# PE turns, scales and shifts the first feature chunk of batches 0 to 13 with diagonal matrices

**Profile.** How to read it: one execution, slowest core, us unless ns; L and a number is a source line. 1 busy time by engine, 2 the same in 40 slices (tenths; PEclk the granted TensorE clock), 3 DMA queues, 4 the chain that set the end, 5 groups by cost and what they waited for, 6 DMA issues and landing times.

```text
span 439.4 us, 6737 instructions
## 1 busy us (share of the span) xinstructions
PE 399.4 (91%) x1896; PEld 334.1 (76%) x1896; DVE 357.8 (81%) x844; ACT 239.3 (54%) x486; POOL 127.5 (29%) x164
## 2 busy tenths in 40 slices
PE   8999999999999999999999999999999998545640
PEld 8887888888888888888888888888888877444540
DVE  3788698787878787878787878787878978999995
ACT  5536254545454545454545454545454328899994
POOL 0040434040404040404040404040400016999950
PEclk9999999999999999999999999999999999998885
DMA  7920743525252525252525252525252519999997
GB/s 295 373 99 1 263 160 154 191 96 191 95 191 95 191 95 191 95 191 95 191 95 191 95 191 95 191 95 191 95 191 95 207 81 362 374 402 425 426 405 284
DMA packets 13389, 85.10 MB, mean 194 GB/s; under 512 B 1728, under 2 KB 1728, under 8 KB 3520
## 3 DMA queue, kind: packets, MB, share of 16 engines
q1 hardware_dynamic: 11072, 68.18, 40.5%
q0 software_dynamic: 2304, 16.78, 10.6%
HBM read 68.18 MB, written 16.78 MB: 193 GB/s over the span
## 4 chain that ended last, share of the span: by engine, by line
PE 81%; DVE 12%; issue 2%; DMA 1%; ACT 1%; POOL 1%; POOLq 0%; DVEq 0%; SPq 0%
PE bank L849 26%; PE bank L850 26%; PE bank L851 26%; DVE arena L812 6%; DVE arena L827 5%; DMA arena<-adj_t_dram 1%; PE bank L997 1%; PE bank L943 1%; DVE alo L524 1%; POOL arena L328 0%; PE bank L856 0%; DVE xlo L524 0%; ACT arena L458 0%; ACT router_rows L491 0%; DVE row_stats L820 0%
## 5 line engine op out<-in xcount | busy, mean ns | idle before, releaser
L849 PE MATMUL bank<-ahi,xhi 128*128 128x512 f32 x256 | 101.2, 395 | 0.5 <-DVE alo L524 0.5
L850 PE MATMUL bank<-alo,xhi 128*128 128x512 f32 x256 | 99.8, 390 | 0.0
L851 PE MATMUL bank<-ahi,xlo 128*128 128x512 f32 x256 | 99.6, 389 | 0.0
L849 PE MATMUL bank<-thi,whi 128*128 128x512 f32 x240 | 93.5, 389 | 0.0
L850 PE MATMUL bank<-tlo,whi 128*128 128x512 f32 x240 | 93.4, 389 | 0.0
L851 PE MATMUL bank<-thi,wlo 128*128 128x512 f32 x240 | 93.4, 389 | 0.0
L272 POOL DMA_DIRECT2D arena<-w_dram x16 | 9.2, 575 | 264.7 <-issue 264.7
L394 ACT ACTIVATE thi<-bank 128x512 fp32r<-128x512 f32 x64 | 37.7, 597 | 78.9 <-PE bank L851 78.3
L524 DVE TENSOR_TENSOR xlo<-arena,xhi 128x512 fp32r<-128x512 f32 x64 | 42.4, 718 | 27.7 <-ACT xhi L363 22.6
L383 ACT ACTIVATE whi<-arena 128x512 fp32r<-128x512 f32 x60 | 32.9, 620 | 56.5 <-DMA arena<-w_dram 56.5
L563 DVE TENSOR_TENSOR tlo<-bank,thi 128x512 fp32r<-128x512 f32 x64 | 43.5, 688 | 24.0 <-ACT thi L394 24.0
(11 more groups left out here) (109 smaller groups left out, 544.4 us busy)
## 6 DMA issues: line engine op xcount, KB each, us to landing
arena<-x_dram SPq DMA_DIRECT2D x32, 1024.0 KB, 4.9
arena<-w_dram POOLq DMA_DIRECT2D x16, 1024.0 KB, 5.1
arena<-adj_t_dram SPq DMA_DIRECT2D x15, 1024.0 KB, 4.8
out_dram<-arena SPq DMA_DIRECT2D x13, 1024.0 KB, 9.7
out_dram<-arena SPq DMA_DIRECT2D x12, 256.0 KB, 3.2
router_rows<-router_dram SPq DMA_DIRECT2D x1, 1026.0 KB, 11.8
arena<-adj_t_dram SPq DMA_DIRECT2D x2, 512.0 KB, 6.9
gamma_beta<-gamma_beta_dram SPq DMA_DIRECT2D x1, 16.0 KB, 8.6
```

The lines of the kernel that those rows point to most:

```text
L849: nc.tensor.matmul(dst, shi, mhi, start=start, stop=False)
L850: nc.tensor.matmul(dst, shi, mlo, start=False, stop=False)
L851: return nc.tensor.matmul(dst, slo, mhi, start=False, stop=stop)
```

**Old kernel.**

| | us |
|---|---|
| median of 3 runs (lowest to highest) | 441.79 (441.53 to 442.37) |
| profiled execution, own time | 441.32 |
| its span | 439.4 |
| POOL L328, affine chunk 128x512, x56 | 46.8 busy, 848 ns each |
| PE L997, transpose 128x128, x240 | 33.7 busy, 301 ns each |
| DVE busy, share of the span | 357.8, 81% |
| DVE idle at L812 and L827 between 376 and 439.4 us | 0.0 |

**Computes.**

```python
scores = x.mean(axis=1) @ router_w + router_b          # x: (16, 512, 512)
top1 = jnp.argmax(scores, axis=-1)                     # one of 4 experts per batch
support = jnp.einsum('bnh,bhk->bnk', x, expert_w[top1])
out = jnp.einsum('bnm,bmk->bnk', adj, support)
# mean, var: per expert and feature, over all nodes of the batches routed to it
inv = jax.lax.rsqrt(var[top1][:, None, :] + BN_EPS)
y = (out - m) * inv * bn_gamma[top1][:, None, :] + bn_beta[top1][:, None, :]
x = _layernorm(x + relu(y), axis=-1)
```

**Modification.** For positions 2 to 15, the first chunk no longer passes through GpSimd. Two sets of four 128x128 diagonal matrices (a scale and a shift per expert) are built once, the scales by DVE before `last_stats(3)`, the shifts by GpSimd after `spread(1)`. For each of the four node blocks PE does one fp32 matmul of the kept `out` chunk with the scale diagonal of the batch's expert, and one of a matrix of ones with the shift diagonal, added in PSUM. The expert is read into a PE register. GpSimd scales three chunks, PE transposes twelve blocks. The loop of the turns is unrolled, the load of x for p + 6 waits for the turn of p, the warm-up has 12 rounds for 14, and the scratch of dynamic DMA is 8,192 bytes.

```diff
@@ -86,6 +86,7 @@
         racc = sb("router_partial", [P, E])
         ones = sb("ones", [P, P])
         ident = sb("ident", [P, P])
+        diagonal = sb("diagonal", [P, 2, E, P])
         scores = sb("scores", [P, E])
         best = sb("best", [P, 1])
         rank = sb("rank", [P, E])
@@ -148,6 +149,7 @@
         bn_done, half_step, mv_done = sem("bn_done"), sem("half_step"), sem("mv_done")
         coef_step, spread_step = sem("coef_step"), sem("spread_step")
         var_done, std_done = sem("var_done"), sem("std_done")
+        diagonal_done = [sem(f"diagonal_{name}_done") for name in ("scale", "shift")]
         term_step, mean_step, scale_done = sem("term_step"), sem("mean_step"), sem("scale_done")
         coef_done, spread_done = sem("coef_done"), sem("spread_done")
         loaded_row = [sem(f"loaded_row{p}") for p in range(B)]
@@ -238,7 +240,8 @@
 
             for p in range(2, B - AHEAD):
 
-                sp.wait_ge(aff_p, C * (p - 1))
+                sp.wait_ge(aff_p, (C - 1) * (p - 1))
+                sp.wait_ge(turned, C * (p + 1))
                 load_rows(p + AHEAD)
                 store_rows(p - 2)
             for p in range(B - AHEAD - 2, B - BY_CHUNK):
@@ -320,11 +323,15 @@
             spread(0)
             spread(1)
 
+            for e in range(E):
+                nc.gpsimd.tensor_scalar(diagonal[:, 1, e, :], ident[:, :], ab[:, 0, e, 1, 0:1], None,
+                                        ALU.mult).then_inc(diagonal_done[1], 1)
+
             def affine(p):
 
                 q, j = p % 2, order[p]
                 pool.wait_ge(turned, C * (p - 1))
-                for c in range(C):
+                for c in range(1, C):
                     nc.gpsimd.tensor_scalar(slot(RING0 + q, c), slot(OUT0 + j, c), coef(0, c, j), coef(1, c, j),
                                             ALU.mult, ALU.add).then_inc(aff_p, 1)
 
@@ -794,6 +801,11 @@
             variances(0)
             last_stats(2)
             scales(0)
+            dve.wait_ge(scale_done, 1)
+            dve.wait_ge(ident_set, 2)
+            for e in range(E):
+                nc.vector.tensor_scalar(diagonal[:, 0, e, :], ident[:, :], ab[:, 0, e, 0, 0:1], None,
+                                        ALU.mult).then_inc(diagonal_done[0], 1)
             last_stats(3)
             variances(1)
             scales(1)
@@ -975,7 +987,7 @@
                 for n in range(2):
                     for k in range(2):
                         part(n, k)
-                warm_up(14)
+                warm_up(12)
                 pe.wait_ge(aff_v, 1)
                 pe.wait_ge(aff_a, 5)
                 for n in range(C):
@@ -983,18 +995,27 @@
                         mm = part(n, k)
                     mm.then_inc(turned, 1)
 
-            def turn(pair, q, first=False):
-
-                j = pair * 2 + q
-                if first:
+            def turn(p):
+
+                q, j = p % 2, order[p]
+                if p < 2:
                     pe.wait_ge(aff_a, 7)
                 else:
-                    pe.wait_ge(aff_p, C * (j - 1))
+                    if p == 2:
+                        pe.wait_ge(diagonal_done[0], E)
+                        pe.wait_ge(diagonal_done[1], E)
+                    e = pe.value_load(top1[0:1, j:j + 1], min_val=0, max_val=E - 1)
+                    pe.wait_ge(aff_p, (C - 1) * (p - 1))
                 for n in range(C):
-                    if not first:
-                        pe.wait_ge(summed, C * (j - 2) + n + 1)
-                    for k in range(C):
-                        mm = nc.tensor.transpose(bank[C * q + n][:, k * P:(k + 1) * P],
+                    dst, nodes = bank[C * q + n], slice(n * P, (n + 1) * P)
+                    if p >= 2:
+                        pe.wait_ge(summed, C * (p - 2) + n + 1)
+                        nc.tensor.matmul(dst[:, 0:P], slot(OUT0 + j, 0)[:, nodes], diagonal[:, 0, bass.ds(e, 1), :].rearrange("p e f -> p (e f)"),
+                                         start=True, stop=False)
+                        nc.tensor.matmul(dst[:, 0:P], ones[:, :], diagonal[:, 1, bass.ds(e, 1), :].rearrange("p e f -> p (e f)"),
+                                         start=False, stop=True)
+                    for k in range(0 if p < 2 else 1, C):
+                        mm = nc.tensor.transpose(dst[:, k * P:(k + 1) * P],
                                                  arena[:, (RING0 + q) * SLOT + k * N + n * P:][:, 0:P], ident[:, :])
                     mm.then_inc(turned, 1)
 
@@ -1003,10 +1024,8 @@
             pe.wait_ge(ident_set, 2)
             pe.wait_ge(bn_done, C * (B - 1) + 2)
             turn_first()
-            turn(0, 1, first=True)
-            with pe.Fori(1, B // 2) as pair:
-                for q in range(2):
-                    turn(pair, q)
+            for p in range(1, B):
+                turn(p)
 
 
 def kernel(x, adj, L0_gnn_router_w, L0_gnn_router_b, L0_gnn_expert_w, L0_gnn_bn_gamma, L0_gnn_bn_beta):
@@ -1024,7 +1043,7 @@
         "gamma_beta": np.ascontiguousarray(np.stack(
             [np.transpose(np.reshape(v, (E, H // 128, 128)), (2, 0, 1)) for v in (L0_gnn_bn_gamma, L0_gnn_bn_beta)], 1)).reshape(128, -1),
     }
-    nc = bacc.Bacc("TRN2", target_bir_lowering=False, num_devices=1)
+    nc = bacc.Bacc("TRN2", target_bir_lowering=False, num_devices=1, dynamic_dma_scratch_size=8192)
     aps = [nc.dram_tensor(f"{k}_dram", v.shape, mb.dt.float32, kind="ExternalInput").ap() for k, v in layout.items()]
     out = nc.dram_tensor("out_dram", layout["x"].shape, mb.dt.float32, kind="ExternalOutput").ap()
     build(nc, *aps, out)
```

**After the run.** The kernel needs nearly the same time, 0.39% more.

The changed kernel takes 443.69 us (median of 11 runs, 442.46 to 444.36) against 441.73 us before: ratio 1.0039, interval 1.0030 to 1.0048. It is slower by 0.4%, about 2 us. Its times lie in two groups, five at 442.46 to 442.58 us and six at 443.69 to 444.36; the profiled execution (442.52 us, span 440.9) is of the shorter group. In the code and the timelines of this document, lines left out are marked by `...`.

The account below looks back on a forecast made before the run. DVE was taken to set the last stage's pace, with DMA full beside it. Of 2.0 us saved (15 x 0.13), 1.2 us were expected to arrive, so 440.6 us, with a range of 439.2 to 443.8.

Parts of the forecast that it names:

- The step that failed: Last stage, GpSimd: its four diagonals delay its first affine by about as much as the dropped chunk, 848 ns.
- The half clock: Last stage, PE: at clock 0.50, two slowed turns or slow register reads cost some 4 us, 444.5 us; slower 0.23.
- turns of 6.6 us: Last stage, PE: a new turn at granted clock 0.50 would take 6.6 us against a position of 3.95.
- DVE's gain: Last stage, DVE: nearly every position takes about 3.95 us instead of 4.08; 15 x 0.13 = 2.0 us off the path.
- The mechanism: Last stage: GpSimd waits for DVE each time, so its chunks start behind most of the layernorm ones.
- DMA allows only part of it: Last stage: DMA engines run nearly full beside DVE, so 1.2 us of DVE's 2.0 us arrive.
- the last 10.4 us: End of the kernel: DMA engines idle 2.2 us there, some of it the last store's latency; before that full.
- The remaining terms: Last stage: PE's turn costs 3.3 us, fitting 3.95 with little left for the register read; DVE's diagonals fit its 1.4 us pause.

Follow-up runs that it names:

- the split load: Changed kernel with the load of x for positions 8 to 15 cut in two, diagonals built where the change has them: 442.31 us, ratio 1.0012.

**Why the prediction was wrong.**

It forecast 1.2 us faster (440.6 us); the kernel became 2 us slower, 443.69 against 441.73 us. The main cause is a gap in the DMA queue at the start of the last stage. In the kernel before, DMA is full from about 366 to 424 us, with 0.2 us idle between 366 and 384 us. In the changed one it stands idle for 2.7 us there, in the one longer execution that was traced for 4.1 us, and since DMA is then full until about 438 us, all of it arrives at the end: in five traced executions of four kernels with the new turns, whose idle time ran from 0.2 to 4.1 us, the span was 438.2 us plus the idle time, to 0.2 us. Without any gap the changed kernel would so have spanned about 1 us less than the 439.4 us before; the gap of 2.7 us turns that into 440.9, the one of 4.1 us into 442.5.

**The step that failed** is that GpSimd's four diagonals delay its first affine "by about as much as the chunk it drops", that is 0.85 us, so that all starts as before. They took 2.34 us, 0.59 us each, against a mean of 848 ns for 512 columns before. The first affine began at 369.90 us instead of 368.06 and, one chunk shorter, ended at 372.15 instead of 371.08. The sum had also put at nothing, without a reason, what hangs on the first turn: the load of x for position 8 used to wait for the affine (issued at 371.11 us) and now waits for the turn (issued at 375.73 us). The four loads issued before it last until about 374 us, so the queue runs dry. Of the 4.6 us some 2 are the new wait with a turn of the old kind, 1.1 the late affine, and the rest mostly the turn's 3.2 us for 1.96. With those four operations moved to a place where GpSimd is idle, and nothing else, the kernel took 440.72 us, ratio to before 0.9976 (0.9965 to 0.9986), which is the size of the forecast. Its gain has two parts, a smaller gap (1.4 us idle) and a pause of PE that fell from 2.75 to 0.87 us; more on the second below. With the load also cut in two, so that its larger part needn't wait for the turn, the gap closed (0.2 us) and it took 440.34 us, ratio 0.9967. The new wait alone, put into the kernel before, gave 441.90 us, ratio 1.0008 (0.9996 to 1.0021): the load, issued at 373.06 us, was still in time, and it takes the late affine and the longer turn besides to empty the queue. The two faster kernels have the unrolled loop and the smaller scratch of dynamic DMA too, so these don't make the loss.

**The half clock, named as the way to the other side, came, but elsewhere.** The prediction had turns of 6.6 us slow down DVE position by position. In fact the late affine leaves PE without work for 2.75 us, and in a traced execution of 444.10 us its granted clock fell to 0.50 behind that pause, which is the lower level, 1.2 GHz. Only the first new turn suffers, 4.84 us for 3.20, and it costs through the load, which goes out at 377.44 us. Six of the eleven executions of the changed kernel had such times (443.69 to 444.36 us) and the same low mean clock (0.978 to 0.980), so they are likely alike, though only one was traced. Filling the pause with matmuls that compute nothing brought nine times of ten to 442.17 to 442.82 us, and all ten mean clocks to 0.983 to 0.986. The median was 442.62 us, by which the pause is 1.1 of the 2 us; by the ratios (1.0026 for 1.0039, with intervals that overlap) it is a third of the loss. How the loss divides is so only roughly known; the rest belongs to the gap that is there at full clock too. The page "TensorE: Matmul & The Clock Gate" of the Trainium skill, section "What's actually happening", says that the gate follows how busy PE has recently been, and, of a kernel's start, that the point of the change varies from run to run. The traces agree, here for a pause in the middle: one kernel ran this turn at 1.00 in one execution and at 0.50 in another.

**DVE's gain was right in kind, and in size by luck.** 3.95 us per position were expected and 3.93 measured (4.08 before); DVE's last operation ends 2.3 us earlier where 2.0 were forecast. But two misses cancel. From position 4 on a position takes 3.88 us (4.09 before), so the gain there is 0.21 us and not 0.13, as the next position's first operation starts 0.07 us before the last layernorm chunk ends. Up to position 4 nothing is gained (383.04 us for 383.08), because the late affine puts DVE 1.0 us behind at position 2. Without the late affine and with the gap closed, DVE ended 3.9 us earlier than before. The mechanism held: the three layernorm chunks take 1.44 us in nearly every position, since GpSimd's affine now begins behind most of them; in the kernel before they took up to 2.4 us beside it. The Trainium skill's page "SBUF — State Buffer", section "SBUF: two separate sides", says that VectorE, in some of its modes, and GpSimd take a shared port pair as a lock and not by halves. The 2.4 us beside GpSimd and 1.44 us apart from it show that the layernorm is slowed beside GpSimd here; no run here tells a lock from a sharing.

**That DMA allows only part of it was right as a limit, wrong in what it implied.** 2.0 us were cut to 1.2 because the queue is nearly full. Ahead of the last 10.4 us the prediction took it as full, while its share from 424 to 429 us was 0.91, another 0.45 us idle. The same fullness means that any idle DMA time early in the stage is lost for good, and the prediction never asked whether the change makes some. In the kernel with early diagonals and split load DVE ends 3.9 us earlier than before and the span is only 1.0 us shorter (438.4 for 439.4): with the gap closed, DMA limits the kernel. So where a kernel here took about the 440.6 us of the forecast, it was with nearly twice the forecast gain of DVE and a smaller part of it arriving.

**The remaining terms held.** A turn was put at 3.3 us and took 3.20; no time for the register read shows between turns (the step from the last block of one turn to the first of the next is 374.71 to 375.49, 0.78 us, the same as between blocks); DVE's four diagonals took 1.24 us in its pause of 1.40 and the last statistics start at 362.46 us, before at 362.49.

What stays open: how exactly the 2 us divide between the gap at full clock and the fallen clock; whether all longer executions, those with the split load among them, are like the one traced; and why one execution began its last stage 1.3 us late.

**What to carry to other kernels.**

Where DMA is full to the end of a stage, count its idle microseconds at the stage's start: in these kernels each went straight to the end, whatever the compute engines gained. For every semaphore that a change moves, ask which transfer waits for it the first time around, when queues are still being filled, and not only in the steady state, where it may have time to spare: DVE first read that position at 398.56 us, 22.8 us after its load was issued, and was never idle between 376 and 424 us. What was lost was the queue's time. Set-up work belongs where its engine is idle, and a pause that it opens on TensorE can cost a second time through the clock.

**What the runs showed of the hardware.**

- GpSimd's scaling of 128x128 fp32 took 0.59 to 0.60 us in both places where it stood (2.34 and 2.38 us for four). The affine of 128x512, which also adds, took 0.75 us right behind it (2.25 us for three) and 848 ns on average in the kernel before. A quarter of the columns and one operation fewer saved only a fifth to a third.
- With fp32 matmuls among the transposes, PE was busy for 34.6 of the 40 us from 384 to 424 us and its granted clock was 1.00 over all of them; with transposes alone (21.4 us busy) in the kernel before, it was 0.91 on average and 0.50 from 404 to 409 us.
- Behind a pause of 2.74 us PE's granted clock fell to 0.50 in one traced execution of the changed kernel; behind 2.75 us in the other, and 2.77 us with the split load, it stayed at 1.00. Behind 0.87 and 0.86 us, in one traced execution each, it stayed at 1.00 too.
